# The node stage trails the edges by five groups of batches instead of six, and waits for one batch fewer

### Which function is being tuned?

```python
x = layernorm(x + attention(x, src, dst, ...))            # softmax over the edges of a target
x = layernorm(x + segment_sum(x[src] * scale, dst))       # "weighted": scale = sum(attr8) * sum(attr64)
x = layernorm(x + relu(concat(x, segment_max(x[dst] - x[src], dst)) @ W + b))        # "max"
h = relu(gcn(x, W1) + b1)                                 # "first_conv"
x = layernorm(x + gcn(h, W2) + b2)                        # "second_conv"
# gcn(x, W): h = x @ W; segment_sum(h[src] * norm, dst)
```

### What was edited?

Two constants differ. Pair c is placed in group c + 5 instead of c + 6, and its load waits for 4c + 17 batches instead of 4c + 18; `CHECKED`, computed from `PAIR_DONE`, stays 48.

```diff
-PAIR_START = 6
-PAIR_DONE = 18
+PAIR_START = 5
+PAIR_DONE = 17
 CHECKED = -(-(BATCHES - PAIR_DONE) // 4)
```

### Where does the old version spend its time?

How to read it: one execution, slowest core, us unless ns; L and a number is a source line. 1 busy time by engine, 2 the same in 40 slices (tenths; PEclk the granted TensorE clock), 3 DMA queues, 4 the chain that set the end, 5 groups by cost and what they waited for, 6 DMA issues and landing times. The chain is left out here.

```text
span 10896.4 us, 153828 instructions
## 1 busy us (share of the span) xinstructions
PE 7267.9 (67%) x30069; PEld 5387.7 (49%) x30070; DVE 5366.8 (49%) x14137; ACT 3163.4 (29%) x8676; POOL 7866.1 (72%) x8330
## 2 busy tenths in 40 slices
PE   5888888856666666566666665666666656666665
PEld 4777777744444444355555554444444434444443
DVE  6666666664444444455555554333333334444444
ACT  2555555543333333345555552000000000000000
POOL 3777777727777777677777775777777767777776
PEclk8888888865555555577777776555555555555555
DMA  5444444443333333333333332222222222222222
GB/s 169 119 118 117 116 117 116 117 120 87 93 92 91 93 92 92 82 84 93 92 92 93 93 92 60 59 63 63 62 63 63 63 53 66 66 65 67 66 66 64
DMA packets 813683, 948.35 MB, mean 87 GB/s; under 512 B 346348, under 2 KB 599703, under 8 KB 813464
## 3 DMA queue, kind: packets, MB, share of 16 engines
q0 software_dynamic: 292864, 654.84, 21.8%
q1 hardware_dynamic: 454088, 260.39, 8.7%
q10 hardware_dynamic: 66640, 32.13, 1.0%
HBM read 853.79 MB, written 60.21 MB: 84 GB/s over the span
## 5 line engine op out<-in xcount | busy, mean ns | idle before, releaser
L405 POOL DMA_INDIRECT c_rows<-rows,idx x3328 | 3141.2, 944 | 1103.2 <-issue 982.6
L1166 PE MATMUL bank<-c_onehot,c_rows 128*128 128x128 f32 x6656 | 2612.3, 497 | 1478.4 <-DMA c_rows<-rows,idx 1328.1
L1128 DVE TENSOR_TENSOR sums<-sums,bank 128x128 f32 x4992 | 1441.8, 289 | 3517.5 <-PE bank L1166 3013.2
L1166 PEld LDWEIGHTS bank<-c_onehot,c_rows 128*128 128x128 f32 x6656 | 1666.1, 311 | 2432.3 <-DMA c_rows<-rows,idx 1877.1
L405 POOL DMA_INDIRECT kv<-kv_rows,idx x1664 | 1572.8, 945 | 692.8 <-issue 509.9
L405 POOL DMA_INDIRECT w_rows<-rows,idx x1664 | 1570.0, 944 | 674.0 <-issue 506.6
L405 POOL DMA_INDIRECT m_rows<-rows,idx x1664 | 1570.1, 944 | 534.3 <-issue 485.5
L1166 PE MATMUL bank<-w_onehot,w_scaled 128*128 128x128 f32 x3328 | 1288.0, 499 | 789.3 <-ACT w_scaled L1142 738.0
L1166 PEld LDWEIGHTS bank<-w_onehot,w_scaled 128*128 128x128 f32 x3328 | 832.0, 312 | 1249.9 <-ACT w_scaled L1142 1194.0
L1142 ACT ACTIVATE w_scaled<-w_rows,w_weight 128x128 f32<-128x128 f32 x1664 | 666.3, 401 | 1377.2 <-DMA w_rows<-rows,idx 984.8
L700 PE MATMUL bank<-q_win,onehotT 128*128 128x128 f32 x3328 | 724.1, 407 | 83.5 <-issue 80.8
(11 more groups left out here) (215 smaller groups left out, 8630.4 us busy)
## 6 DMA issues: line engine op xcount, KB each, us to landing
w_a<-in_attr SPq DMA_DIRECT2D x208, 256.0 KB
m_resets<-start_pos SPq DMA_DIRECT2D x208, 256.0 KB
c_rows<-rows,idx POOLq DMA_INDIRECT x3328, 2.5
kv<-kv_rows,idx POOLq DMA_INDIRECT x1664, 2.8
w_rows<-rows,idx POOLq DMA_INDIRECT x1664, 2.5
m_rows<-rows,idx POOLq DMA_INDIRECT x1664, 2.5
idx<-in_src_tiles SPq DMA_DIRECT2D x1040, 4.0 KB
a_masks<-masks SPq DMA_DIRECT2D x208, 72.0 KB
```

Source lines behind the costliest of these rows:

```text
L405: pool.indirect_dma_start(ring[:, slot, :], None, table, bass.IndirectOffsetOnAxis(ap=mem.idx[:, slot:slot + 1], axis=0)).then_inc(mem.gat ...
L1128: nc.vector.tensor_tensor(window, window, mem.bank[bank][:, k % 4 * P:(k % 4 + 1) * P], ALU.add).then_inc(added, 1)
L1166: nc.tensor.matmul(mem.bank[bank][:, k % 4 * P:(k % 4 + 1) * P], source, onehot[:, m % 2, k, :], start=True, stop=True).then_inc(sums_read ...
```

### How fast was the old version?

| what | value |
| --- | --- |
| time, median of 3 runs (10897.0 to 10900.8) | 10899.92 us |
| profiled execution: its own time / its span | 10899.08 us / 10896.4 us |
| GpSimd busy | 7866.1 us (72%) |
| TensorE matmul busy / VectorE busy | 7267.9 us (67%) / 5366.8 us (49%) |
| indirect gather of 128 rows: duration, and idle time before the next | 0.94 us, 0.30 us |
| idle time of GpSimd between the last gather of weighted and the first of max | 27.45 us |
| the same from max to first_conv | 61.43 us |
| max pass, pair 46: load of its sums issued at | 6621.90 us |
| max pass: the eight window adds that follow on VectorE | from 6623.52 us, 3.23 us long |
| max pass: an index load for gathers behind a pair's loads, issued at | 6583.55 us |
| second_conv, pair 46: the last operation of pair 45's combine / load of pair 46's sums issued | 10846.54 us, 0.42 us long / 10847.07 us |

### What was predicted before the run?

GpSimd's gathers set the pace within passes, the node stage bounds only each pass's end; four links save 25.6 us with nothing added inside, giving 10874 us (0.24% faster), range 10868 to 10886 us.

### Did it help?

The edit hardly moved the run time (-0.28%).

With the change the kernel took 10871.38 us (median; 10869.54 to 10873.87), the kernel before 10901.02 us on the same chip: 0.9972 of the time, 95% interval 0.9964 to 0.9981, or 29.6 us less. The span of the profiled execution fell from 10896.4 to 10867.8 us (its own time is 10869.54 us). About 1 us of the gain lies outside the span: the profiled execution's own time exceeded its span by 2.7 us before and by 1.7 us after.

What follows compares the result with a forecast made beforehand.

Steps and rivals of the forecast that it cites:

- one link of the chain: End of each pass, one load-to-next-load interval saved: weighted 4.16 us, max 10.33, first_conv 5.03, second_conv 6.06.
- The sum of links, 25.6 us: Ends of all four passes: together 25.6 us saved, all on the path that sets the kernel's end.
- The smaller wait is met already in the sum passes: Sum passes: load already waits for the previous pair's combine, done after the required adds; nothing added inside the passes.
- in the max pass a load slips by 4.9 us: Max pass: adds come one step later, so each load slips 4.9 us, and the index load behind it too.
- some 6 us of slack remain: Max pass: index load issued at 6583.55 us, its gathers estimated near 6597 us; some 6 us spare after transfer.
- The way to the other side: Max pass: slack smaller, about 1.2 us lost at some 45 pairs, 54 us; about 10928 us; slower by over 0.2%: 0.03.

### Why was the prediction right?

The prediction was 10874 us, and the kernel took 10871.38. Its main step was that only the end of each pass counts, since GpSimd's gathers set the pace up to there, and that each of the four passes ends one link of the chain "load, combine, next load" sooner, because two pairs of 128 nodes instead of three fall behind the last batch. That is the main cause of the result: the idle time of GpSimd behind the weighted, max and first_conv passes fell from 27.45, 61.43 and 28.03 us to 23.09, 48.17 and 23.08 us, the stretch behind the last gather of the kernel from 26.3 to 20.6 us, and these four are 28.3 of the 28.6 us between the two profiled spans. With one pair more behind the edges instead, seven groups, the kernel was 24.0 us slower, with about the same links in the other direction.

*The sum of links, 25.6 us.* It came out a little small against the 29.6 us measured first, and closer to the 27.3 us of a second comparison of the same two kernels, where the kernel before took 10913.11 us; it lies inside both intervals (0.9964 to 0.9981 of the time is 21 to 39 us less, 0.9965 to 0.9985 is 16 to 38). About 1 us of each difference is no part of the span from the first to the last instruction: an execution's own time exceeds its span by 2.7 to 2.8 us in the kernel before and by 1.7 us in the changed one. The prediction has no term for this, and its cause is not known; the kernel with seven groups shows 1.7 us too. Between the median spans the second comparison saved 26.4 us, the change in the max pass alone 10.3 us (link 10.33), the change in the other three passes alone 14.9 us (links 15.3), and seven groups cost 25.3 us (links 25.6). In the first comparison the profiled spans differ by 28.6 us, and the 3 us above the links lie behind the max pass, forecast at 10.33 us and measured at 13.26. There the stretch from the last gather to the next pair's load, in which the last batches are finished, was 25.7 us long, against 28.5 us both in the kernel before and in a second trace of the changed kernel. The prediction had no reason for those 3 us. What shortened that stretch stays open.

*The smaller wait is met already in the sum passes; in the max pass a load slips by 4.9 us and some 6 us of slack remain for the index load behind it.* This held. In second_conv after the change the combine of pair 46 ended at 10824.09 us and pair 47's load went out at 10824.17. In max the load of a pair slipped from the end of the combine to the end of the eight adds behind it. VectorE's timeline after the change:

```profile
6577.16 0.42 DVE L958 SCALAR_TENSOR_TENSOR max_r<-max_r,max_x_in 128x256 f32<-128x256 f32 x1
...
6579.23 3.24 DVE L1229 TENSOR_TENSOR sums<-sums,bank 128x128 f32 x8 [0.71 <-issue]
```

SyncE's:

```profile
6582.66 0.51 SPq L895 DMA_DIRECT2D max_sumsT<-sums  x1
6583.36 0.44 SPq L897 DMA_DIRECT2D max_x_in<-rows  x1
6584.09 0.34 SPq L415 DMA_DIRECT2D idx<-in_src_tiles  x1
```

The combine ended at 6577.58 us and the adds at 6582.47; the load followed at 6582.66, 5.1 us behind the combine (forecast 4.9). The index load went out at 6584.09 us, and the first of the gathers that use it, those of the third batch from the end of the pass, began at 6592.52 us, 8.4 us later (23 gathers ahead of the last, at 6621.22 us). With the place moved alone, a gather that had to wait for such a load began 3.04 us behind its issue. By that 5.4 us were left over, near the 6 of the forecast. The gathers of the pass took 2076.3 us, 2076.0 before.

*The way to the other side was that this slack is smaller than read.* It did not happen, but a wait longer by one batch is enough to bring it about. With five groups and the old wait, one batch more, the kernel took 124 us longer than the kernel before, as GpSimd idled 152 us more in the max pass than in the changed kernel: 146 instead of 36 us until index loads, which stood in SyncE's queue behind a pair's load, and 49 instead of 4 us until gather buffers came free. So the two constants belong together: the wait moved alone gave nothing (ratio 1.0), the place moved alone lost 124 us, both together gained 27 to 30 us.

### What carries over to other kernels?

A stage that trails a paced loop costs only what of it falls behind the loop's last step; count the items there, and read the price of one from two successive waits at the end of a pass, not from its busy time. When such a stage is moved closer to the loop, look at what else stands behind its wait in the same queue: the load of the next work must still have slack when that wait grows, and a constant that is free at one value can cost several times the gain at the next. Pieces measured one by one (one pass, the other passes, one item more) that add up to the whole are a better proof than the whole alone.

### What did the hardware show that was not expected?

The same kernel took 25.7 us in one execution and 28.5 us in another from the last gather of max to the next pair's load, with the same instructions. The views by stretch of the two executions of the changed kernel (length, then busy us and count of TensorE, its weight loads, VectorE, ScalarE, GpSimd; granted TensorE clock; DMA share; GB/s) differ in the granted clock. The first:

```profile
6621.00:6633.00 12.00, 6.62 (x28) 5.55 (x28) 6.40 (x17) 5.34 (x14) 0.94 (x1) 0.59 0.30 36
6633.00:6647.00 14.00, 8.34 (x56) 7.96 (x56) 7.47 (x25) 5.62 (x15) 0.00 (x0) 0.88 0.07 21
```

The second:

```profile
6625.00:6637.00 12.00, 6.28 (x28) 5.24 (x28) 5.53 (x15) 4.79 (x13) 1.11 (x2) 0.61 0.34 37
6637.00:6654.00 17.00, 9.89 (x56) 9.51 (x56) 7.98 (x26) 6.18 (x16) 0.00 (x0) 0.80 0.06 17
```

The second half holds 56 matmuls in both: 8.34 us busy at a mean granted clock of 0.88, 9.89 us at 0.80, both means between the clock's two levels (0.5 is 1.2 GHz, 1 is 2.4 GHz). So 1.55 us of busy time are what these rows show. That they made the stretch shorter is not shown, and another run speaks against the clock as the whole cause. In the kernel with the smaller wait alone the same stretch was 27.8 us long, although its 56 matmuls took still less:

```profile
6642.00:6658.00 16.00, 8.10 (x56) 7.72 (x56) 8.02 (x27) 6.35 (x17) 0.00 (x0) 0.84 0.07 18
```

What shortened the one stretch to 25.7 us is open.

"TensorE: Matmul & The Clock Gate" (section "What's actually happening") of the Trainium skill says that the clock of this engine is throttled by default, at one of two levels, and that the point at which it rises varies from run to run. The two executions of the changed kernel differ in that way, 0.88 against 0.80 over 56 matmuls. They were not taken side by side (the kernel before took 10901.02 us beside the first and 10913.11 us beside the second), so the chip may have a part in it.
